# Turning split queries and keys by DMA instead of TensorE in an adjacency attention kernel

## The chip, the cores and the metric

The kernel runs on one core of a Trainium2 chip. Its time is the device time of one execution in microseconds; the time before is the median of three runs. One more execution was taken by the hardware profiler, and its trace is what is read below. Engines: PE is TensorE, PEld its weight loads, DVE VectorE, ACT ScalarE, POOL GpSimd, SP the engine that issues most of the DMAs.

## What is computed

With x of 8192 x 256 and an integer adjacency of 8192 x 8192, the layer is a masked softmax over cosine scores, a weighted sum of the rows of x, and a layer norm:

```python
Qn = normalise(x @ Wq.T)            # 8192 x 128
Kn = normalise(x @ Wk.T)            # 8192 x 128
att = softmax(where(adj > 0, Kn @ Qn.T, -9e15), axis=1)
prop = att @ x                      # rows with no neighbour keep x
h = 0.5 * prop + 0.5 * x
out = layernorm(x + h)              # over the 256 columns, eps 1e-5
```

## The kernel before

The output rows are cut into 16 blocks of 512 (the keys of a block). Each block goes over all 8192 columns in 32 steps of 256 (the queries of a step). In a step, `scores` makes two tiles of 128 queries x 512 keys in PSUM, from keys and queries each split into a high and a low fp16 part (three products a tile). ScalarE takes the exponential (`exps`, L393), VectorE multiplies by the mask (`masks`, L572), ScalarE rounds the result to fp16 (`high`, L388), VectorE takes what is left (`low`, L578), and TensorE adds the product with x into the accumulators two or three steps later. The adjacency comes by DMA as int32 in chunks of two steps into two buffers (`load_adj`, L219, 4 DMAs of 256 KB), ScalarE packs it to bytes (`pack`, L382), VectorE turns it in blocks of 32 (`transpose_mask`, L563).

Block 0 does more: beside its own 32 steps it prepares queries, keys and x for everything that follows. A "half" h, from 0 to 31, is 256 rows of x, two halves to a block of keys; step n prepares half n + 4 or n + 3. For each half, in fp32:

- TensorE `project(h)` (L809) multiplies x^T with both weights into one PSUM bank, rows on the partitions. Halves 1 and 3 have banks of their own; all others from 4 on share `qk_bank`, so project(h) waits until normalise(h-1) has read it.
- ScalarE `square(h)` (L361), VectorE `sum_squares(h)` (L539, L541), GpSimd `inverse_norm(h)` (L314, a power of -0.5), VectorE `normalise(h)` (L547) writes `qkn`.
- TensorE `transpose(h)` (L821) turns `qkn` with four fp32 transposes into `tr_bank`, so that the 128 features are on the partitions.
- `split(h)` makes the high parts on ScalarE (L366 queries, L370 keys) and the low parts on VectorE (L555, L557). Queries of all halves stay in `qh`, `ql` in SBUF. Keys of blocks 0 and 1 stay in `kk`; those of later blocks go by DMA to `k_store` in DRAM (L249, 256 KB every second step, 2 KB a partition) and are loaded one block ahead later on (`load_k`, L275).
- GpSimd also takes the last column off x (`x_less`, L321) and makes the low part of x (`x_low`, L328); ScalarE makes the high part (`x_high`, L375).

Every engine works its queue in the order in which the program writes it. In step n of block 0 the orders are, VectorE: normalise(n+3), split(n+2), masks(n), low(n-1), sum_squares(n+4), transpose_mask every second step; ScalarE: split(n+2), exps(n), high(n-1), pack, square(n+4), x_high(n); GpSimd: x_less(n), inverse_norm(n+4), x_low(n); TensorE: scores(n), half of weighted_0(n-2), project(n+4), the other half, transpose(n+3). SP issues, on even n, the store of k_split and the load of x^T (512 KB); on odd n, the load of x rows (4 DMAs of 128 KB, after x_low(n)) and the next adjacency chunk.

Of the kernel before, what the change touches and what calls it, by code (L numbers as in the profile page):

```python
# [8 lines left out]


def adjacency_attention(nc, x, x_t, adj, w_t_q, w_t_k, out):

# [41 lines left out]
    E_SQ = 23  # L54
    E_OUT = 29
    AHEAD = 4
    EB = 4
    HK = STEP * P
    TOTAL = BLOCKS * STEPS
# [6 lines left out]
    out_tiles = out.rearrange("(q b c t) d -> b q c (t d)", q=QUADS, b=BLOCKS, c=LANES, t=TB)  # L66
    adj_tiles = adj.rearrange("(r b c t) (q x w) -> b x q c t r w",
                              r=QUADS, b=BLOCKS, c=LANES, t=TB, q=QUADS, x=CHUNKS, w=CW)
    k_store = nc.dram_tensor("k_split", (BLOCKS, P, 2 * ROWS), FP16, kind="Internal").ap()

    ctx = ExitStack()
    with ctx:
# [3 lines left out]
        def sem(name):  # L76
            return ctx.enter_context(nc.semaphore(name))
# [6 lines left out]
        qh = sb("qh", [P, N], FP16)  # L84
        ql = sb("ql", [P, N], FP16)
# [36 lines left out]
        xs = [x_row[:], y[:]]  # L122
        sq = acc_s[:, 0, :]
        qkn = acc_s[:, 1, :]
        k_split = [acc_s[:, 2 + u, :].bitcast(FP16) for u in range(2)]

        sums = xt[:].rearrange("p a h c -> p (a h c)").bitcast(FP16)\
                    .rearrange("p (e w k c) -> p e w k c", e=2, w=2, k=4)
# [7 lines left out]
        qk_bank, tr_bank = acc[:, 2, :], acc[:, 3, :]  # L136

        def qk_p(h):
            return acc[:, 0, :] if h in (1, 3) else qk_bank

        def qk_t(h):
            return acc[:, 1, :] if h in (1, 3) else tr_bank

        def bank_users(h):

            return h - 1 if h <= AHEAD else h

        def k_place(h):
            b = h // 2
            return kk[:, b, :] if b < 2 else k_split[b % 2]  # L150

        w_loaded = sem("w_loaded")
        const_set, ident_set = sem("const_set"), sem("ident_set")
# [4 lines left out]
        split_hi, split_lo = sem("split_hi"), sem("split_lo")  # L158
        x_diff, x_hi, x_lo = sem("x_diff"), sem("x_hi"), sem("x_lo")
        k_stored = [sem("k_stored0"), sem("k_stored1")]  # L160

        adj_loaded = [sem("adj_loaded0"), sem("adj_loaded1")]
        k_next = sem("k_next")
# [47 lines left out]
        def _(sp):  # L211
# [31 lines left out]
            for n in range(STEPS):  # L243
                if n % 2 == 0:
                    b = n // 2
                    if b >= 2:

                        sp.wait_ge(split_lo, 2 * b + 2)
                        sp.dma_start(k_store[b], k_split[b % 2]).then_inc(k_stored[b % 2], 16)  # L249
                    if 0 < b and b + 3 < BLOCKS:  # L250
                        sp.wait_ge(projected, 2 * (b + 1) + 2)
                        load_xt(b + 3)
                else:
                    b = n // 2 + 2
                    if b < BLOCKS:
                        sp.wait_ge(x_lo, 2 * (b - 2) + 2)
                        load_x(xs[b % 2], b, xs_loaded[b % 2])
                if n % CHUNK_STEPS == CHUNK_STEPS - 1 and n < STEPS - 1:
                    c = (n + 1) // CHUNK_STEPS + 2
                    sp.wait_ge(adj_packed, CHUNK_STEPS * (c - 1))  # L260
                    load_adj(c // CHUNKS, c % CHUNKS, c % 2)

            for u in range(2):
                sp.wait_ge(k_stored[u], 16 * (BLOCKS // 2 - 1))

            def loads(i, c0):
                for u in range(2):
# [4 lines left out]
            def load_k(nxt):  # L272

                sp.wait_ge(scores_ready, STEPS * (nxt - 1))
                sp.dma_start(kk[:, bass.ds(nxt % 2, 1), :].rearrange("p a n -> p (a n)"), k_store[nxt])\  # L275
                  .then_inc(k_next, 16)


# [78 lines left out]
        def _(act):  # L357
# [3 lines left out]
                nc.scalar.activation(sq, qk_p(h), ACT.Square).then_inc(squared, 1)  # L361

            def split(h):
                b, u = h // 2, h // 2 % 2
                act.wait_ge(transposed, h + 1)
                nc.scalar.copy(qh[:, HK * h:HK * (h + 1)], qk_t(h)[:, 0:HK]).then_inc(split_hi, 1)  # L366
                if b >= 4:
                    act.wait_ge(k_stored[u], 16 * (b // 2 - 1))
                at = HK * (h % 2)
                nc.scalar.copy(k_place(h)[:, at:at + HK], qk_t(h)[:, HK:2 * HK]).then_inc(split_hi, 1)  # L370

            def x_high(h):
                b, t = h // 2, 2 * (h % 2)
# [35 lines left out]
            def copy_z(i):  # L409
                act.wait_ge(z_ready, i + 1)  # L410
                if isinstance(i, int) and i == 0:

                    for u in range(2):
                        act.wait_ge(k_stored[u], 16 * (BLOCKS // 2 - 1))
# [52 lines left out]
            square(3)  # L467
            pack(0, 0, 1)
            for n in range(STEPS):
                if n + 2 < STEPS:  # L470
                    split(n + 2)
                exps(n, n)
                if n > 0:
                    high(n - 1, (n - 1) % EB)
                if n > 1:
                    c = n // CHUNK_STEPS + 1
                    if n % CHUNK_STEPS == 0:
                        act.wait_ge(adj_loaded[c % 2], LOAD * (c // 2 + 1))
# [57 lines left out]
        def _(dve):  # L536
# [6 lines left out]

            def normalise(h):
                dve.wait_ge(rn_ready, h + 1)
                wait(dve, transposed, h)
                nc.vector.tensor_tensor(qkn.rearrange("p (a h) -> p a h", h=H),  # L547
                                        qk_p(h).rearrange("p (a h) -> p a h", h=H),
                                        rn[:].unsqueeze(2).to_broadcast([P, TB, H]), ALU.mult).then_inc(normed, 1)

            def split(h):
                at = HK * (h % 2)

                dve.wait_ge(split_hi, 2 * h + 2)
                nc.vector.tensor_tensor(ql[:, HK * h:HK * (h + 1)], qk_t(h)[:, 0:HK], qh[:, HK * h:HK * (h + 1)],  # L555
                                        ALU.subtract)
                nc.vector.tensor_tensor(k_place(h)[:, ROWS + at:ROWS + at + HK], qk_t(h)[:, HK:2 * HK],  # L557
                                        k_place(h)[:, at:at + HK], ALU.subtract).then_inc(split_lo, 1)

            def transpose_mask(n_c, slot):  # L560
                dve.wait_ge(adj_packed, n_c + CHUNK_STEPS)
# [120 lines left out]
            for n in range(STEPS):  # L682
                if n + 3 < STEPS:
                    normalise(n + 3)
                if n + 2 < STEPS:
                    split(n + 2)
                n_c = n // CHUNK_STEPS * CHUNK_STEPS
                masks(n, n_c, n)
                if n > 0:
                    low(n - 1, (n - 1) % EB)  # L690
                if n + AHEAD < STEPS:
                    sum_squares(n + AHEAD)
                if n % CHUNK_STEPS == CHUNK_STEPS - 1:
                    transpose_mask(n_c + CHUNK_STEPS, n // CHUNK_STEPS % 2 ^ 1)
# [100 lines left out]
        def _(pe):  # L795
            pe.wait_ge(w_loaded, 32)

            def project(h):
                b = h // 2
                if h == 0:  # L800
                    pe.wait_ge(xt_head, 16)
                else:
                    pe.wait_ge(xt_loaded[b % 2], 16 * (b // 2 + 1))
                if h >= 2:
                    pe.wait_ge(normed, bank_users(h))
                for j in range(STEP):
                    at = (2 * (h % 2) + j) * P
                    for d in range(DH):
                        last = nc.tensor.matmul(qk_p(h)[:, 2 * H * j:2 * H * (j + 1)], xt[:, b % 2, d, at:at + P],  # L809
                                                w_t[:, d, :], start=(d == 0), stop=(d == DH - 1))  # L810
                last.then_inc(projected, 1)

            def transpose(h):
# [1 line left out]
                    pe.wait_ge(ident_set, 2)  # L815
                pe.wait_ge(normed, h + 1)
                if h >= 2:
                    pe.wait_ge(split_lo, bank_users(h))
# [8 lines left out]
            def scores(n, m0, s, k_off):  # L827
                wait(pe, exp_done, n - 1)
                for u in range(STEP):
                    at = P * (STEP * m0 + STEP * s + u)  # L830
                    q_hi, q_lo = qh[:, bass.ds(at, P)], ql[:, bass.ds(at, P)]
# [122 lines left out]
            project(3)  # L954
            transpose(2)
            for n in range(STEPS):
                pe.wait_ge(split_lo, max(n + 1, 2))
                scores(n, 0, n, 0)
                if n >= LAG_0:
                    weighted_0(n - LAG_0, (0,))  # L960
# [86 lines left out]
```

## Time and profile before

| | us |
|---|---|
| median of 3 runs | 2074.23 (2073.96 to 2074.90) |
| profiled execution | 2074.97, span 2073.2 |
| TensorE busy | 2049.1 |
| VectorE busy | 1782.0 |
| ScalarE busy | 1718.4 |
| GpSimd busy | 133.9 |

The span is the time from the first to the last instruction on the core. A busy time is the union of an engine's instructions; matmuls are pipelined, and their ends are modelled, so starts tell more than durations. The granted TensorE clock is at or near its full level over the whole span (0.997 in the mean). Block 0 takes about the first 205 us, and GpSimd does nearly all its work there. In times from the trace, the distance from one start to the next on the same engine is what an instruction takes of its queue; the duration shown is a little longer, since one is drained while the next begins.

### The profile page before, as it was taken

The page shows a single profiled execution, that of the slowest core. Times are in us where ns is not written, and L with a number is a line of the kernel's source. Part 1 is how long each engine was busy: PE and PEld are TensorE (multiplying, and loading weights), DVE is VectorE, ACT ScalarE, POOL GpSimd, SP SyncE. Part 2 cuts the span into 40 slices and gives each one's busy share as a digit, 9 for nine tenths or more (in the row PEclk, how much of TensorE's full clock was granted, in tenths as well). Part 3 has the DMA queues.
Part 4 walks back from the last instruction along what each step waited for, and adds up shares of the span by engine and source line. Part 5 has one row for each costly group of instructions (what it writes and reads, how often), then busy time and mean ns, then how long its engine had stood idle before and what let it go on. Part 6 is the DMA issues. An engine that isn't in the chain of part 4 may idle for free.

```text
span 2073.2 us, 35629 instructions
## 1 busy us (share of the span) xinstructions
PE 2049.1 (99%) x11196; PEld 1123.5 (54%) x11196; DVE 1782.0 (86%) x2210; ACT 1718.4 (83%) x2177; POOL 133.9 (6%) x138
## 2 busy tenths in 40 slices
PE   7999999999999999999999999999999999999998
PEld 5555455555555555555555555555555555555676
DVE  6888998988989888898988889898898989889776
ACT  5777888888888888888888888888888888888786
POOL 3545000000000000000000000000000000000000
PEclk9999999999999999999999999999999999999999
DMA  8777777767667676766767667677766767676663
GB/s 185 190 195 182 153 153 152 154 147 146 142 145 155 142 156 145 151 139 146 157 146 149 146 144 151 138 154 152 152 138 141 156 150 150 145 151 142 133 144 70
DMA packets 557407, 310.27 MB, mean 150 GB/s; under 512 B 20272, under 2 KB 545584, under 8 KB 557360
## 3 DMA queue, kind: packets, MB, share of 16 engines
q1 hardware_dynamic: 553744, 301.28, 68.2%
q10 hardware_dynamic: 3616, 8.39, 1.3%
q8 instruction: 26, 0.43, 0.1%
q14 instruction: 21, 0.17, 0.0%
HBM read 297.53 MB, written 12.06 MB: 149 GB/s over the span
## 4 chain that ended last, share of the span: by engine, by line
PE 87%; DVE 7%; issue 2%; POOL 2%; ACT 1%; DMA 1%; ACTq 0%; SPq 0%; POOLq 0%; DVEq 0%
PE acc L897 15%; PE acc L895 15%; PE acc L873 13%; PE sc L834 10%; PE sc L835 10%; PE sc L836 10%; PE acc L911 4%; PE acc L913 3%; PE acc L915 3%; DVE ex L572 3%; DVE pl L578 2%; POOL rn L314 2%; PE acc L926 1%; PE acc L928 1%; PE acc L927 1%
## 5 line engine op out<-in xcount | busy, mean ns | idle before, releaser
L572 DVE SCALAR_TENSOR_TENSOR ex<-mask,ex 128x1024 f32<-128x1024 int8 x512 | 645.4, 1261 | 222.0 <-ACT ex L393 219.5
L393 ACT ACTIVATE ex<-sc 128x1024 f32<-128x1024 f32 x512 | 523.6, 1023 | 287.5 <-PE sc L836 258.9
L578 DVE TENSOR_TENSOR pl<-ex,ph 128x1024 f16<-128x1024 f32 x512 | 625.1, 1221 | 9.4 <-ACT ph L388 9.3
L382 ACT ACTIVATE packed<-raw 128x1024 int8<-128x1024 int32 x512 | 542.1, 1059 | 12.0 <-DMA raw<-adj 12.0
L895 PE MATMUL acc<-ph,xh 128*128 128x512 f16 x1456 | 551.8, 379 | 0.0
L897 PE MATMUL acc<-pl,xh 128*128 128x512 f16 x1456 | 551.8, 379 | 0.0
L388 ACT CAST ph<-ex 128x1024 f16<-128x1024 f32 x512 | 531.6, 1038 | 0.4 <-DVE ex L572 0.4
L834 PE MATMUL sc<-kk,qh 128*128 (+1 forms) x1024 | 389.0, 380 | 0.0
L835 PE MATMUL sc<-kk,qh 128*128 (+1 forms) x1024 | 388.7, 380 | 0.0
L836 PE MATMUL sc<-kk,ql 128*128 (+1 forms) x1024 | 388.6, 379 | 0.0
L897 PEld LDWEIGHTS acc<-pl,xh 128*128 128x128 f16 x1456 | 142.5, 98 | 171.8
L895 PEld LDWEIGHTS acc<-ph,xh 128*128 128x128 f16 x1456 | 142.5, 98 | 171.8
L873 PE MATMUL acc<-ph,xl 128*128 128x256 f16 x728 | 198.4, 273 | 0.0
L563 DVE STREAM_TRANSPOSE mask<-packed 128x512 int32<-128x512 int32 x256 | 180.1, 704 | 1.4 <-ACT packed L382 1.4
L873 PE MATMUL acc<-xt,t_sum 128*128 128x256 f16 x1092 | 178.7, 273 | 0.0
L836 PEld LDWEIGHTS sc<-kk,ql 128*128 128x128 f16 x1024 | 100.4, 98 | 121.3 <-issue 1.0
L835 PEld LDWEIGHTS sc<-kk,qh 128*128 128x128 f16 x1024 | 100.4, 98 | 77.7 <-issue 0.6
L834 PEld LDWEIGHTS sc<-kk,qh 128*128 128x128 f16 x1024 | 100.4, 98 | 77.6 <-issue 0.5
L344 POOL TENSOR_TENSOR rstd<-var_e,minus_half 128x4 f32<-128x4 f32 x15 | 15.1, 1007 | 1803.0 <-DVE var_e L665 1803.0
L911 PE MATMUL acc<-ph,xh 128*128 128x512 f16 x336 | 127.3, 379 | 1.3 <-ACT acc_s L399 1.3
L915 PE MATMUL acc<-ph,xl 128*128 128x512 f16 x336 | 127.3, 379 | 0.0
L913 PE MATMUL acc<-pl,xh 128*128 128x512 f16 x336 | 127.3, 379 | 0.0
(103 smaller groups left out, 2043.3 us busy)
## 6 DMA issues: line engine op xcount, KB each, us to landing
raw<-adj SPq DMA_DIRECT2D x1024, 256.0 KB, 4.5
x_row<-x SPq DMA_DIRECT2D x96, 128.0 KB, 2.5
xt<-x_t SPq DMA_DIRECT2D x15, 512.0 KB, 5.9
out<-y ACTq DMA_DIRECT2D x60, 128.0 KB, 2.4
y<-x SPq DMA_DIRECT2D x32, 128.0 KB, 2.6
k_split<-acc_s SPq DMA_DIRECT2D x14, 256.0 KB, 5.2
kk<-k_split SPq DMA_DIRECT2D x14, 256.0 KB, 2.8
xt<-x_t SPq DMA_DIRECT2D x2, 256.0 KB, 4.3
```

Source lines behind the costliest of these rows:

```text
L382: nc.scalar.activation(packed[:, slot, g * part:g * (part + 1), :], raw[slot][:, g * part:g * (part + 1), :], ACT.Sign).then_inc(adj_packe ...
L388: nc.scalar.copy(ph[:, slot, :], ex[:, slot, :]).then_inc(hi_done, 1)
L393: nc.scalar.activation(ex[:, s % EB, :], sc[:, (s + 1) % 2].rearrange("p a n -> p (a n)"), ACT.Exp, scale=1.0 / SCALE ** 2).then_inc(exp_d ...
L572: nc.vector.scalar_tensor_tensor(both, mask[:, slot, :, STEP * pair:STEP * (pair + 1)].rearrange("p n a -> p a n"), 0.0, both, ALU.is_gt, ...
L578: nc.vector.tensor_tensor(pl[:, slot, :], ex[:, slot, :], ph[:, slot, :], ALU.subtract)\
L834: nc.tensor.matmul(place, q_hi, k_hi, start=True, stop=False)
L835: nc.tensor.matmul(place, q_hi, k_lo, start=False, stop=False)
L836: last = nc.tensor.matmul(place, q_lo, k_hi, start=False, stop=True)
L873: return nc.tensor.matmul(place, features, exps, start=start, stop=last_step, skip_group_check=True)
L895: nc.tensor.matmul(acc[:, f, :], x_hi_f, ph[:, slot, cols], start=False, stop=False, skip_group_check=True)
L897: nc.tensor.matmul(acc[:, f, :], x_hi_f, pl[:, slot, cols], start=False, stop=False, skip_group_check=True)
L911: nc.tensor.matmul(acc[:, f, :], x_hi_f, ph[:, slot, cols], start=(m == 0 and u == 0), stop=False, skip_group_check=True)
```

## The change

From half 4 on (`BY_PE = 4`), the four TensorE transposes of a half and the splits after them are gone. Instead the high and low parts are made with the rows still on the partitions, from `qkn` in SBUF: `row_high` on ScalarE after exps(n), `row_low` on VectorE after low(n-1), both for half n + 3. They write `rows`, in two buffers that take turns. SP then issues two DMAs for each half at the end of its iteration n: one that turns the queries' 128 x 512 fp16 from SBUF to SBUF into the new tile `qq`, and a store of the keys to `k_store`, which now holds rows of 256 fp16 values. `load_k` turns 512 such rows on loading, once a block for blocks 2 to 15. TensorE waits in step n for the turned queries (`q_turned`) instead of for the low part. The bank `tr_bank`, free of transposes from half 4 on, becomes the projection bank of odd halves, so that project(h) waits for normalise(h-2).

```diff
+    BY_PE = 4
-    k_store = nc.dram_tensor("k_split", (BLOCKS, P, 2 * ROWS), FP16, kind="Internal").ap()
+    k_store = nc.dram_tensor("k_split", (BLOCKS, ROWS, 2 * H), FP16, kind="Internal").ap()
...
-        k_split = [acc_s[:, 2 + u, :].bitcast(FP16) for u in range(2)]
+        rows = [acc_s[:, 2 + u, :].bitcast(FP16).rearrange("p (a w j c) -> p a w j c", a=2, w=2, j=STEP) for u in range(2)]
...
         def qk_p(h):
-            return acc[:, 0, :] if h in (1, 3) else qk_bank
+            if h in (1, 3):
+                return acc[:, 0, :]
+            return tr_bank if h >= BY_PE and h % 2 else qk_bank
...
             for n in range(STEPS):
                 if n % 2 == 0:
                     b = n // 2
-                    if b >= 2:
-
-                        sp.wait_ge(split_lo, 2 * b + 2)
-                        sp.dma_start(k_store[b], k_split[b % 2]).then_inc(k_stored[b % 2], 16)
...
+                h = n + 3
+                if BY_PE <= h < STEPS:
+                    sp.wait_ge(row_lo, h - BY_PE + 1)
+                    q_rows = rows[h % 2][:, 0].rearrange("p w j c -> p (w j c)")
+                    sp.dma_start_transpose(qq[:, h].rearrange("p w (j c) -> p (w j) c", j=STEP), q_rows)\
+                      .then_inc(q_turned[h % 2], 16)
+                    sp.dma_start(k_store[h // 2, HK * (h % 2):HK * (h % 2 + 1)].rearrange("(j p) (w c) -> p w j c", j=STEP, w=2),
+                                 rows[h % 2][:, 1]).then_inc(k_stored[h % 2], 16)
...
-                sp.dma_start(kk[:, bass.ds(nxt % 2, 1), :].rearrange("p a n -> p (a n)"), k_store[nxt])\
+                sp.dma_start_transpose(kk[:, bass.ds(nxt % 2, 1), :].rearrange("p a (w n) -> p (a w) n", w=2), k_store[nxt])\
                   .then_inc(k_next, 16)
...
+            def row_high(h):
+
+                act.wait_ge(normed, h + 1)
+                if h >= BY_PE + 2:
+
+                    act.wait_ge(q_turned[h % 2], 16 * ((h - BY_PE) // 2))
+                    act.wait_ge(k_stored[h % 2], 16 * ((h - BY_PE) // 2))
+                nc.scalar.copy(rows[h % 2][:, :, 0], qkn.rearrange("p (j a c) -> p a j c", j=STEP, a=2)).then_inc(row_hi, 1)
...
             for n in range(STEPS):
-                if n + 2 < STEPS:
+                if n + 2 < BY_PE:
                     split(n + 2)
                 exps(n, n)
+                if BY_PE <= n + 3 < STEPS:
+                    row_high(n + 3)
...
+            def row_low(h):
+                dve.wait_ge(row_hi, h - BY_PE + 1)
+                nc.vector.tensor_tensor(rows[h % 2][:, :, 1], qkn.rearrange("p (j a c) -> p a j c", j=STEP, a=2),
+                                        rows[h % 2][:, :, 0], ALU.subtract).then_inc(row_lo, 1)
...
                 if n + 3 < STEPS:
                     normalise(n + 3)
-                if n + 2 < STEPS:
+                if n + 2 < BY_PE:
                     split(n + 2)
                 n_c = n // CHUNK_STEPS * CHUNK_STEPS
                 masks(n, n_c, n)
                 if n > 0:
                     low(n - 1, (n - 1) % EB)
+                if BY_PE <= n + 3 < STEPS:
+                    row_low(n + 3)
...
-                if h >= 2:
-                    pe.wait_ge(normed, bank_users(h))
+                if 2 <= h <= BY_PE:
+                    pe.wait_ge(normed, h - 1)
+                elif h == BY_PE + 1:
+
+                    pe.wait_ge(split_lo, 3)
+                elif h > BY_PE:
+                    pe.wait_ge(normed, h - 1)
...
-                pe.wait_ge(split_lo, max(n + 1, 2))
+                if n < BY_PE:
+                    pe.wait_ge(split_lo, max(n + 1, 2))
+                else:
+                    pe.wait_ge(q_turned[n % 2], 16 * ((n - BY_PE) // 2 + 1))
                 scores(n, 0, n, 0)
...
-                if n + 3 < STEPS:
+                if n + 3 < BY_PE:
                     transpose(n + 3)
```

## Rows read from the trace of the kernel before

**Rows 1.** The page, engines: busy us, share of the span, instructions.

```profile
PE 2049.1 (99%) x11196; PEld 1123.5 (54%) x11196; DVE 1782.0 (86%) x2210; ACT 1718.4 (83%) x2177; POOL 133.9 (6%) x138
```

**Rows 2.** Chain of waits, 101 to 109 us: shares by engine and line.

```profile
by line: POOL rn L314 25.4%; DVE ex L572 22.7%; issue 16.0%; DVE pl L578 14.2%; DVE ql L555 10.3%; DVE acc_s L557 8.3%; DVE ss L539 7.6%; DVE ss_c L541 2.2%; DVE acc_s L547 0.9%
```

**Rows 3.** Timeline of VectorE: start us, duration us, engine, line, operation, out<-in.

```profile
22.93 1.22 DVE L572 SCALAR_TENSOR_TENSOR ex<-mask,ex 128x1024 f32<-128x1024 int8 x1
...
101.72 0.69 DVE L547 TENSOR_TENSOR acc_s<-acc,rn 128x512 f32<-128x512 f32 x1 [1.12 <-POOL rn L314]
102.33 0.41 DVE L555 TENSOR_TENSOR ql<-acc,qh 128x256 f16<-128x256 f32 x1
...
103.00 1.90 DVE L572 SCALAR_TENSOR_TENSOR ex<-mask,ex 128x1024 f32<-128x1024 int8 x1
104.81 1.21 DVE L578 TENSOR_TENSOR pl<-ex,ph 128x1024 f16<-128x1024 f32 x1
105.95 0.67 DVE L539 TENSOR_REDUCE ss<-acc_s 128x4 f32<-128x512 f32 x1
106.66 0.17 DVE L541 TENSOR_SCALAR ss_c<-ss 128x4 f32<-128x4 f32 x1
...
107.95 0.69 DVE L547 TENSOR_TENSOR acc_s<-acc,rn 128x512 f32<-128x512 f32 x1 [0.47 <-POOL rn L314]
```

**Rows 4.** Timeline of GpSimd in the same step.

```profile
101.66 1.16 POOL L328 TENSOR_TENSOR xl<-x_row,xh 128x510 f16<-128x510 f32 x1
102.77 1.04 POOL L321 TENSOR_TENSOR x_row<-x_row 128x510 f32<-128x510 f32 x1
106.91 1.01 POOL L314 TENSOR_TENSOR rn<-ss_c,minus_half 128x4 f32<-128x4 f32 x1 [3.10 <-DVE ss_c L541]
```

**Rows 5.** TensorE: two of the timeline; weight loads of project, 35 to 195 us.

```profile
105.66 0.60 PE L821 MATMUL acc<-ident,acc_s 128*128 128x128 f32 x4
...
106.09 0.38 PE L834 MATMUL sc<-kk,qh 128*128 128x512 f16 x1
...
L809 PEld LDWEIGHTS acc<-t_sum,xt 128*128 128x128 f32 x203 | 36.5, 189 | 14.1 <-issue 9.7 <-DMA xt<-x_t 0.4
```

**Rows 6.** Timeline of ScalarE: the split's first copy, with its wait.

```profile
106.29 0.37 ACT L366 CAST qh<-acc 128x256 f16<-128x256 f32 x1 [0.63 <-PE acc L821]
```

**Rows 7.** Timelines of GpSimd and VectorE at the end of block 0.

```profile
198.18 2.17 POOL L328 TENSOR_TENSOR xl<-x_row,xh 128x510 f16<-128x510 f32 x1 [1.06 <-ACT xh L375]
200.31 2.02 POOL L321 TENSOR_TENSOR x_row<-x_row 128x510 f32<-128x510 f32 x1
...
200.06 1.37 DVE L572 SCALAR_TENSOR_TENSOR ex<-mask,ex 128x1024 f32<-128x1024 int8 x1
201.35 2.05 DVE L578 TENSOR_TENSOR pl<-ex,ph 128x1024 f16<-128x1024 f32 x1
203.33 0.70 DVE L563 STREAM_TRANSPOSE mask<-packed 128x512 int32<-128x512 int32 x1
```

**Rows 8.** Timeline of SP's queue: the store of keys after an adjacency load.

```profile
114.21 0.62 SPq L249 DMA_DIRECT2D k_split<-acc_s  x1
```

**Rows 9.** Windows (last three: clock, DMA share, GB/s); landing of k_split, 98 to 125 us.

```profile
109.90:122.30 12.40, 12.40 (x61) 7.30 (x61) 10.75 (x16) 9.38 (x15) 6.21 (x7) 1.00 0.73 192
...
98.00:105.20 7.20, 7.20 (x36) 4.09 (x35) 6.05 (x9) 5.37 (x10) 3.13 (x3) 1.00 1.00 216
105.20:106.80 1.60, 1.60 (x11) 1.01 (x10) 1.56 (x4) 0.97 (x3) 0.00 (x0) 1.00 1.03 403
...
DMA to landing us min/median/max: 5.1/5.1/5.2
```

**Rows 10.** Later blocks: a wait of ScalarE, the engines' window, landing of adjacency loads.

```profile
ACT packed L382 <- DMA raw<-adj: 0.8, 1, 0.8
...
215.00:2060.00 1845.00, 1840.89 (x10198) 999.85 (x10197) 1599.86 (x1928) 1561.61 (x1944) 27.06 (x30) 1.00 0.69 146
...
raw<-adj SPq DMA_DIRECT2D x950, 256.0 KB, 4.5
```

More of the change, by code:

```diff
@@ L83, in adjacency_attention @@
         t_sum = sb("t_sum", [P, STEPS - PLAIN, 4, P], FP16)
-        qh = sb("qh", [P, N], FP16)
-        ql = sb("ql", [P, N], FP16)
+        qq = sb("qq", [P, STEPS, 2, HK], FP16)
         kk = sb("kk", [P, 2, 2 * ROWS], FP16)
@@ L138, in qk_p @@
         def qk_p(h):
-            return acc[:, 0, :] if h in (1, 3) else qk_bank
+            if h in (1, 3):
+                return acc[:, 0, :]
+            return tr_bank if h >= BY_PE and h % 2 else qk_bank
         def qk_t(h):
             return acc[:, 1, :] if h in (1, 3) else tr_bank
[L144 to L150, printed above, removed]
         w_loaded = sem("w_loaded")
@@ L160, in adjacency_attention @@
         k_stored = [sem("k_stored0"), sem("k_stored1")]
+        row_hi, row_lo, q_turned = sem("row_hi"), sem("row_lo"), [sem("q_turned0"), sem("q_turned1")]
         adj_loaded = [sem("adj_loaded0"), sem("adj_loaded1")]
@@ L261, in _ @@
                     load_adj(c // CHUNKS, c % CHUNKS, c % 2)
+                h = n + 3
[6 more added lines that the diff above has]
+                                 rows[h % 2][:, 1]).then_inc(k_stored[h % 2], 16)
             for u in range(2):
-                sp.wait_ge(k_stored[u], 16 * (BLOCKS // 2 - 1))
+                sp.wait_ge(k_stored[u], 8 * (STEPS - BY_PE))
             def loads(i, c0):
@@ L363, in split @@
             def split(h):
-                b, u = h // 2, h // 2 % 2
                 act.wait_ge(transposed, h + 1)
-                nc.scalar.copy(qh[:, HK * h:HK * (h + 1)], qk_t(h)[:, 0:HK]).then_inc(split_hi, 1)
-                if b >= 4:
-                    act.wait_ge(k_stored[u], 16 * (b // 2 - 1))
+                nc.scalar.copy(qq[:, h, 0, :], qk_t(h)[:, 0:HK]).then_inc(split_hi, 1)
                 at = HK * (h % 2)
-                nc.scalar.copy(k_place(h)[:, at:at + HK], qk_t(h)[:, HK:2 * HK]).then_inc(split_hi, 1)
+                nc.scalar.copy(kk[:, h // 2, at:at + HK], qk_t(h)[:, HK:2 * HK]).then_inc(split_hi, 1)
+            def row_high(h):
[4 more added lines that the diff above has]
+                nc.scalar.copy(rows[h % 2][:, :, 0], qkn.rearrange("p (j a c) -> p a j c", j=STEP, a=2)).then_inc(row_hi, 1)
             def x_high(h):
@@ L413, in copy_z @@
                     for u in range(2):
-                        act.wait_ge(k_stored[u], 16 * (BLOCKS // 2 - 1))
+                        act.wait_ge(k_stored[u], 8 * (STEPS - BY_PE))
+                        act.wait_ge(q_turned[u], 8 * (STEPS - BY_PE))
                 nc.scalar.copy(z.rearrange("p t d -> p (t d)"), sc[:, 0].rearrange("p a n -> p (a n)")).then_inc(z_copied, 1)
@@ L545, in normalise @@
                 dve.wait_ge(rn_ready, h + 1)
-                wait(dve, transposed, h)
+                wait(dve, transposed, min(h, BY_PE))
                 nc.vector.tensor_tensor(qkn.rearrange("p (a h) -> p a h", h=H),
@@ L554, in split @@
                 dve.wait_ge(split_hi, 2 * h + 2)
[L555 to L558, printed above, removed]
+                nc.vector.tensor_tensor(qq[:, h, 1, :], qk_t(h)[:, 0:HK], qq[:, h, 0, :], ALU.subtract)
+                nc.vector.tensor_tensor(kk[:, h // 2, ROWS + at:ROWS + at + HK], qk_t(h)[:, HK:2 * HK],
+                                        kk[:, h // 2, at:at + HK], ALU.subtract).then_inc(split_lo, 1)
+            def row_low(h):
+                dve.wait_ge(row_hi, h - BY_PE + 1)
+                nc.vector.tensor_tensor(rows[h % 2][:, :, 1], qkn.rearrange("p (j a c) -> p a j c", j=STEP, a=2),
+                                        rows[h % 2][:, :, 0], ALU.subtract).then_inc(row_lo, 1)
             def transpose_mask(n_c, slot):
@@ L817, in transpose @@
                 if h >= 2:
-                    pe.wait_ge(split_lo, bank_users(h))
+                    pe.wait_ge(split_lo, h - 1)
                 for a in range(2):
@@ L829, in scores @@
                 for u in range(STEP):
-                    at = P * (STEP * m0 + STEP * s + u)
-                    q_hi, q_lo = qh[:, bass.ds(at, P)], ql[:, bass.ds(at, P)]
+                    at = m0 + s
+                    q_hi, q_lo = [qq[:, at, w, P * u:P * (u + 1)] for w in range(2)]
                     k_hi, k_lo = kk2[:, bass.ds(k_off, ROWS)], kk2[:, bass.ds(k_off + ROWS, ROWS)]
```

## The prediction

> **What bounds the kernel now.** I read the page first: TensorE is busy 99% of 2073.2 us [rows 1]. That is a busy share, and it does not say what sets the pace of block 0, the only block in which this change touches the engines. So I read the chain of waits over one step of block 0 next, and there TensorE does not appear: it is VectorE all the way round, with GpSimd's power between [rows 2]. The reader should see a closed ring: L547 (normalise) -> L555, L557 (split) -> L572 (masks) -> L578 (low) -> L539, L541 (sum_squares) -> POOL L314 (inverse_norm) -> the next L547. By starts of one step [rows 3, 4]: L547 101.72 to 102.33 is 0.61; the two splits to 103.00, 0.67; masks to 104.81, 1.81; low to 105.95, 1.14; sum to 106.66, 0.71; L541 to the start of L314 at 106.91, 0.25; L314 to the next L547 at 107.95, 1.04. The sum is 6.23 us. The only idle time is that behind L314, in which the turning of the mask (L563) is hidden when it falls there.
>
> TensorE's own work in a step is nearly as long, and that makes it look like the bound. It goes through scores, weighted_0, project and transpose with no gap, but its weight loads for project have waited 9.7 us over 160 us of block 0 [rows 5], about 0.4 us a step, for the single projection bank to be read by L547. So two things run at 6.22 us, and the ring is the one that cannot be shortened by taking work from TensorE.
>
> **What is taken from TensorE.** Four transposes a half: first start 105.66, next scores matmul 106.09 [rows 5], 0.43 us. For 28 halves that would be 12.0 us, the obvious gain. With it goes the wait for the one projection bank, under 0.1 us of matmul time a step. TensorE alone would then run at about 5.7 us. But nothing in the ring waits for TensorE, so I cost this at 0: the ring at 6.2 us or more covers it. It would be worth its 12 us only if the ring shrank below 5.8.
>
> **What changes on ScalarE.** Two copies from PSUM of 256 columns go (0.37 us each [rows 6]), one of 512 columns from SBUF comes in their place: as many columns, so I take them as equal. row_high stands after exps and before high(n-1), and needs normalise of the same step. It delays high by about 0.5 us; high then ends about 2.3 us after the inverse norm is ready, while low cannot start before 2.1 us, and by the next part not before about 3. ScalarE has idle time before L366 in each step (0.63 us, [rows 6]). Cost 0.
>
> **What changes on VectorE.** Two splits of 256 columns (0.67 us together) go; row_low of 512 comes, placed after low. Its price: 256 columns take 0.33 us from start to start and 1024 (L578) 1.14 [rows 3], so 512 take 0.60. By counting alone the ring is 0.07 us shorter.
>
> But the order changes, and I think that this decides. The splits stood between normalise and masks, and GpSimd's x_low and x_less run exactly then: L328 from 101.66, L321 from 102.77 to 103.81 [rows 4]. Masks starts at 103.00 inside L321 and takes 1.90 us; L572 alone takes 1.22 us (the one at 22.93 [rows 3]). So 0.67 us of each step are already lost to GpSimd, and the rest of GpSimd's 2.1 us is hidden behind normalise and the splits. How the two engines share is shown by the end of block 0 [rows 7]: x_low starts at 198.18 beside low and takes 2.17 in place of 1.16 us; masks is issued at 200.06 before that x_low ends, and passes with 1.37 us; x_less, issued at 200.31, takes 2.02 in place of 1.04; low, issued at 201.35, takes 2.05 in place of 1.21. They take turns whole instructions at a time, and each engine's next one waits behind the other's. The splits and normalise read PSUM beside GpSimd and are not slowed (0.41 and 0.69 us [rows 3]); row_low reads two SBUF operands, as low does.
>
> The Trainium skill says the same in SBUF — State Buffer, section "SBUF: two separate sides": a VectorE instruction with two SBUF inputs and a GpSimd instruction hold the shared port pair exclusively for a whole instruction. By that rule the ring must grow where VectorE's instructions are brought nearer to GpSimd's; the trace agrees (masks 1.90 against 1.22 us).
>
> The new ring, from the inverse norm ready at R. Normalise to R+0.61. Masks is issued then, but x_low has begun at R-0.06 and lets go after about 1.0 us (masks of 200.06 began its own 1.14 us at 200.21, 0.10 before the next L321). So masks runs R+0.95 to R+2.09, ahead of x_less. Low is issued at R+2.09 behind x_less and takes 1.98 from start to start, as at 201.35: R+4.07. row_low to R+4.67, sum to R+5.38, L541 to R+5.63, L314 to R+6.67. The ring is 6.67 us where it was 6.23: +0.44 us. It runs so while a half is prepared, steps 1 to 27: 27 x 0.44 = +11.9 us. If exps is late and x_less goes first, masks ends at R+3.09 as today and the ring is 6.67 + 0.16. If the turns come out the other way the ring shrinks; that is the rival below. In the last steps of block 0 the transposes and two splits are gone, at most 1 us, which I leave out.
>
> **What is added on the queues.** After the x and adjacency loads of an odd step, SP issues the turn of the queries (128 KB, SBUF to SBUF) and the store of the keys (128 KB in rows of 256 bytes; today 256 KB in rows of 2 KB each two steps). SP waits in order: the x load waits for x_low, the adjacency follows, and the next transfer, today k_split, is issued at 114.21 [rows 8]. That is 6.3 us after R = 107.95, the start of the next L547 [rows 3]. Row_low is long done. Its landing: k_split in this same place lands 5.1 us after issue [rows 9]. Then scores takes 1.5 us and exps 1.0. So for a half of an odd step exps is done 13.9 us after that R, and its masks want it between two rings later plus 0.95 (14.3) and plus 1.9 (15.2). It is in time by 0.4 to 1.3 us if the turn lands like the plain store. Each us beyond adds one to two steps, 14 us in all.
>
> Transfer time: per two steps the 16 engines are busy 0.73 of 12.4 us = 9.05 us [rows 9]. k_split goes, 0.65 us at 403 GB/s. Four transfers of 512 rows of 256 bytes come. Below, they take 0.33 us each (131 KB at 403 GB/s); above, every row costs what a 512-byte adjacency row costs at 216 GB/s, 1.21 us. That makes 9.7 to 13.2 us against 13.3 us of two new rings: hidden, at the upper end barely. No row shows a turn. Its bound below is 0.33 us; above I take the 4.5 us of an adjacency load [rows 10], since a turn may well not stream. I take 1.2, the nearest by row size. What it costs when the cover is gone is a rival.
>
> The Trainium skill differs from itself here: Advanced Engine Details and Errata, section "X-Bar Transpose (TRN2)", has transposing DMAs as fast as plain ones, while VectorE: DVE Perf Modes, section "The three transpose paths", has 1309 ns for one 128x128. An estimate from the latter is 5.2 us for our four, and by it the result would be the slow rival's upper end; by the former the sum above stands. No row of before bears on either.
>
> **Later blocks.** kk is now turned on loading, 256 KB, 14 times, issued once a block between x_row and the adjacency loads, with half a block until its use. The adjacency behind it is already 0.8 us late for ScalarE there, and TensorE takes no harm: it is busy 1840.9 of 1845 us of the later blocks [rows 10]. 1.6 us more (1024 rows at the price above, 2.4, less 0.8) is absorbed in the two-step lead of scores over exps. I take 0; if nothing absorbs it, 14 x 1.6 = 22 us.
>
> **Sum.** The profiled execution took 2074.97 us (its span of 2073.2 and 1.8 around it), 0.7 above the median of three, 2074.23. 2074.97 + 11.9 = 2086.9; I say 2087. A difference of 0.2% (4 us) is about what a measurement of this kernel can tell from none.
>
> **Rivals.**
> - *The turn is slow and the queues become the bound.* With a turn of T us, two steps need 9.05 - 0.65 + 2 x 1.21 + 2T = 10.8 + 2T. It decides from T = 1.25 on. T = 2.4 gives 15.6 us, 7.8 a step, 27 x 1.57 = +42: 2117. T = 4.5 gives 19.8, 9.9 a step, +99: 2174, and the kk loads would begin to hold the adjacency too. For it: rows of 256 bytes, a queue busy 0.73 already, and a landing in time by only 0.4 us. Against it: nothing in the trace. Chance 0.30.
> - *GpSimd's x_less slips behind low and row_low (faster).* If VectorE keeps its turn over instructions issued back to back, x_less falls beside sum_squares, which reads one operand. Then the ring is R+0.95, masks 1.14, low 1.14, row_low 0.60, sum and L541 0.96, L314 1.04 = 5.83: 27 x -0.40 = -10.8 us, 2064; TensorE at 5.7 would just allow it. It decides from the point at which masks, low and row_low pass without one wait. Against it: at 201.35 L578 was caught behind L321 with no gap before it [rows 7]. Chance 0.15.
> - *No change.* The lost turn and the shorter ring cancel, or only some steps lose it: within 4 us. Chance 0.09.
>
> **Numbers.** Forecast 0.46, own range 2079 to 2095. Faster 0.15, same 0.09, slower 0.46 + 0.30 = 0.76. The range reaches down to near the fast rival and up over the slow one's middle: 2066 to 2140; outside remain the last part of the fast rival and turns of over 3 us.
>
> **What would show it.** Steps of block 0: L572's successor at about 1.5 us from issue, low at 2 us instead of 1.21, a ring of 6.67 us from one inverse norm to the next, TensorE idle about 0.9 us a step and no longer waiting in project. If TensorE's scores or VectorE's masks wait for the turned queries, the slow rival is at work. If low stays at 1.21 us and the step is under 6 us, the fast one. Wrong altogether if the step is still 6.22, or if later blocks change by more than 4 us.

## The result

The changed kernel takes 2129.89 us (median of 4 runs, 2128.62 to 2131.47) against 2074.10 us before: ratio 1.027, interval 1.0256 to 1.0284, so +55.8 us. The prediction had the direction right and the size wrong: 2087 forecast, +12 us, with a rival at 2117 to 2174 for another reason than the one found below. All of it is in block 0. The copy of the first block's accumulators starts at 221.5 us before and at 277.9 us after, 56.4 us later; the spans differ by 56.5 us.

Page of the changed kernel, span and engines:

```profile
span 2129.7 us, 35377 instructions
...
PE 2045.5 (96%) x11084; PEld 1112.1 (52%) x11084; DVE 1782.1 (84%) x2182; ACT 1710.7 (80%) x2149; POOL 158.3 (7%) x138
```

Against [rows 1], TensorE's and ScalarE's busy times are down a little, and GpSimd's is up by 24 us with the same 138 instructions: they wait inside their own durations. Chain of waits, 100 to 125 us, shares, then its pieces (start us, us, what):

```profile
by line: DMA k_split<-acc_s 31.7%; SPq L218 17.6%; ACT ph L397 12.5%; SPq L261 10.5%; ACT packed L391 7.7%; issue 6.3%; DVE pl L594 4.9%; POOL rn L317 4.1%; DVE acc_s L559 2.8%; DVE ss L551 2.4%; DVE acc_s L573 2.4%; DVE ss_c L553 0.7%; ACT
...
100.51 0.97 ACT packed L391
...
103.86 1.31 SPq L261
...
105.21 3.83 DMA k_split<-acc_s
...
109.14 0.04 ACT acc_s L379
...
109.67 1.05 ACT ph L397
...
110.74 1.23 DVE pl L594
```

In [rows 2] the chain was a ring of VectorE and GpSimd. Now it leaves the engines: from ScalarE's pack (L391) to SP, which issues the next adjacency load only when pack has freed its buffer (L218), then the turn (L261), then the store of the keys, 3.83 us to its landing, and from there to row_high (L379) on ScalarE. The timelines of VectorE, ScalarE and SP show the two kinds of step that alternate:

```profile
104.89 0.69 DVE L559 TENSOR_TENSOR acc_s<-acc,rn 128x512 f32<-128x512 f32 x1 [1.12 <-POOL rn L317]
105.49 1.56 DVE L588 SCALAR_TENSOR_TENSOR ex<-mask,ex 128x1024 f32<-128x1024 int8 x1
110.74 1.23 DVE L594 TENSOR_TENSOR pl<-ex,ph 128x1024 f16<-128x1024 f32 x1 [3.68 <-ACT ph L397]
...
114.48 0.69 DVE L559 TENSOR_TENSOR acc_s<-acc,rn 128x512 f32<-128x512 f32 x1 [0.47 <-POOL rn L317]
115.09 1.56 DVE L588 SCALAR_TENSOR_TENSOR ex<-mask,ex 128x1024 f32<-128x1024 int8 x1
116.81 1.82 DVE L594 TENSOR_TENSOR pl<-ex,ph 128x1024 f16<-128x1024 f32 x1 [0.15 <-ACT ph L397]
118.55 0.68 DVE L573 TENSOR_TENSOR acc_s<-acc_s 128x512 f16<-128x512 f32 x1
...
121.15 0.69 DVE L559 TENSOR_TENSOR acc_s<-acc,rn 128x512 f32<-128x512 f32 x1 [1.12 <-POOL rn L317]
...
109.14 0.62 ACT L379 CAST acc_s<-acc_s 128x512 f16<-128x512 f32 x1 [5.76 <-DMA k_split<-acc_s]
...
103.86 1.31 SPq L261 DMA_TRANSPOSE qq<-acc_s  x1
105.21 0.69 SPq L263 DMA_DIRECT2D k_split<-acc_s  x1
...
115.53 2.02 POOL L324 TENSOR_TENSOR x_row<-x_row 128x510 f32<-128x510 f32 x1
```

From L559 at 114.48 to the next at 121.15 is 6.67 us: the step that the prediction worked out from [rows 3, 4, 7], with masks at 1.56 us ahead of x_less, x_less at 2.02 and low held at 1.82. But the step before it, 104.89 to 114.48, takes 9.59 us. In it low waits 3.68 us for ScalarE's high, and high stands behind row_high, which waited 5.76 us for a DMA. That wait is `k_stored[h % 2]` in the diff: there are two row buffers, row_high(h) overwrites the one of half h - 2, and the store that reads it was issued last in SP's queue, behind x rows and 1 MB of adjacency.

Waits of 35 to 225 us (who <- for whom: us in total, times, longest):

```profile
ACT acc_s L379 <- DMA k_split<-acc_s: 67.7, 12, 6.5
DVE pl L594 <- ACT ph L397: 44.2, 23, 4.4
...
PE sc L857 <- DMA qq<-acc_s: 21.3, 12, 2.2
```

ScalarE's wait overlaps idle time that it has anyway (it waits for normalise in each step). The 44 us that low loses are what reaches the chain: 23 waits, of which about 12 are the long ones of every second step. Over the whole of block 0 there are 13 such steps, of 9.53 to 10.29 us, 9.78 us in the mean. The scores wait for turned queries too, at most 2.2 us at a time, beside the longer wait. In the later blocks nothing changed: from the copy of the first block's accumulators to the end of the span it is 1851.8 us, and 1851.7 before. The turned load of the keys takes SP 1.29 us to issue where the plain one took 0.37 us, and lands in 3.2 us where the plain one took 2.8.

### The profile page after: what moved, and what is told of

It reads as the page before. It is cut to its first block, busy times and chain, and to the rows that moved or that the text cites. A ratio compares the mean times of both kernels' runs of the same rounds, so it can differ in the third digit from the quotient of the medians.

```text
span 2129.7 us, 35377 instructions
## 1 busy us (share of the span) xinstructions
PE 2045.5 (96%) x11084; PEld 1112.1 (52%) x11084; DVE 1782.1 (84%) x2182; ACT 1710.7 (80%) x2149; POOL 158.3 (7%) x138
## 4 chain that ended last, share of the span: by engine, by line
PE 87%; DVE 3%; DMA 3%; ACT 2%; SPq 2%; issue 1%; POOL 1%; ACTq 0%; POOLq 0%; DVEq 0%
PE acc L918 15%; PE acc L920 15%; PE acc L896 13%; PE sc L857 10%; PE sc L859 10%; PE sc L858 10%; PE acc L934 3%; PE acc L936 3%; PE acc L938 3%; DMA k_split<-acc_s 2%; ACT ph L397 1%; SPq L218 1%; PE acc L949 1%; PE acc L951 1%; PE acc L950 1%
## 5 line engine op out<-in xcount | busy, mean ns | idle before, releaser
L588 DVE SCALAR_TENSOR_TENSOR ex<-mask,ex 128x1024 f32<-128x1024 int8 x512 | 636.3, 1243 | 227.1 <-ACT ex L402 224.6
L594 DVE TENSOR_TENSOR pl<-ex,ph 128x1024 f16<-128x1024 f32 x512 | 633.1, 1237 | 61.7 <-ACT ph L397 61.6
L391 ACT ACTIVATE packed<-raw 128x1024 int8<-128x1024 int32 x512 | 541.9, 1059 | 18.3 <-DMA raw<-adj 18.3
L857 PE MATMUL sc<-kk,qq 128*128 (+1 forms) x1024 | 389.6, 380 | 27.6 <-DMA qq<-acc_s 27.6
L859 PE MATMUL sc<-kk,qq 128*128 (+1 forms) x1024 | 389.9, 381 | 0.0
L858 PE MATMUL sc<-kk,qq 128*128 (+1 forms) x1024 | 389.8, 381 | 0.0
L859 PEld LDWEIGHTS sc<-kk,qq 128*128 128x128 f16 x1024 | 100.5, 98 | 121.7 <-issue 1.5
L857 PEld LDWEIGHTS sc<-kk,qq 128*128 128x128 f16 x1024 | 100.4, 98 | 113.7 <-DMA qq<-acc_s 34.4
L858 PEld LDWEIGHTS sc<-kk,qq 128*128 128x128 f16 x1024 | 100.4, 98 | 79.1 <-issue 0.8
```

The lines of the kernel that those rows point to most:

```text
L391: nc.scalar.activation(packed[:, slot, g * part:g * (part + 1), :], raw[slot][:, g * part:g * (part + 1), :], ACT.Sign).then_inc(adj_packe ...
L588: nc.vector.scalar_tensor_tensor(both, mask[:, slot, :, STEP * pair:STEP * (pair + 1)].rearrange("p n a -> p a n"), 0.0, both, ALU.is_gt, ...
L594: nc.vector.tensor_tensor(pl[:, slot, :], ex[:, slot, :], ph[:, slot, :], ALU.subtract)\
```

## The experiments

Two theories stood at first. A: +12 us is the longer ring, and the rest is row_high waiting for a store issued too late (buffer reuse and order on SP). B, the slow rival of the prediction: the turn itself is slow and the queues are the bound.

**Four row buffers (e1).** They lie in entries 14 to 21 of t_sum, which nothing else uses in block 0.

```diff
-        rows = [acc_s[:, 2 + u, :].bitcast(FP16)... for u in range(2)]
+        RB = 4
+        rows = [t_sum[:, 14 + 2 * u:16 + 2 * u]... for u in range(RB)]
...
-                if h >= BY_PE + 2:
...
-                    act.wait_ge(k_stored[h % 2], 16 * ((h - BY_PE) // 2))
+                if h >= BY_PE + RB:
...
+                    act.wait_ge(k_stored[h % RB], 16 * ((h - BY_PE) // RB))
```

> The changed kernel with four row buffers instead of two (they lie in the part of t_sum that is unused in block 0, each with its own semaphores). Theory A, buffer reuse: of the +56 us, +12 is the longer ring of VectorE and GpSimd (6.67 us a step) and +44 is row_high waiting every second step for the store of half h-2, which SP issues behind an adjacency load. Then row_high waits for no store here, two steps take 13.3 us, and the time is 2086 to 2092. Rival B, the slow turn of the prediction: the queues are the bound, more buffers only move the wait to the scores (waiting for qq), and the time stays at 2110 or more.

Measured 2089.20 us, ratio to before 1.0079 (1.0062 to 1.0096). Theory A, inside its numbers; 40.7 us below the changed kernel. No step is long any more (6.66 to 6.68 us once the pattern has settled, one of 6.81), and row_high waits for no store. VectorE, then the waits of 35 to 200 us:

```profile
112.64 0.69 DVE L556 TENSOR_TENSOR acc_s<-acc,rn 128x512 f32<-128x512 f32 x1 [0.47 <-POOL rn L319]
...
119.31 0.69 DVE L556 TENSOR_TENSOR acc_s<-acc,rn 128x512 f32<-128x512 f32 x1 [1.12 <-POOL rn L319]
...
ACT t_sum L381 <- DVE acc_s L556: 27.2, 21, 2.1
...
PE sc L858 <- DMA qq<-t_sum: 19.2, 11, 2.0
```

**A plain copy in place of the turn (e7).**

```diff
-                    sp.dma_start_transpose(qq[:, h].rearrange("p w (j c) -> p (w j) c", j=STEP), q_rows)\
+                    sp.dma_start(qq[:, h].rearrange("p w n -> p (w n)"), q_rows)\
```

> The changed kernel, with the turn of the queries replaced by a plain SBUF to SBUF copy of the same 128 KB (the queries of halves 4 to 31 are then not turned, so the scores are other numbers). Theory A: the wait is for the store's place in the queue and for its landing, so the time falls only by what the turn adds to issue and landing, at most 1 us per two steps, 14 us in all: 2116 to 2130. Rival B (a slow turn): the time falls to 2085 to 2100.

Measured 2132.49 us (2126.99 to 2137.70), ratio 1.0296 (1.0276 to 1.0316): 2.5 us above the range of theory A, and nothing is won, which rules out B. ScalarE's row_high waits as long as before:

```profile
108.49 0.62 ACT L379 CAST acc_s<-acc_s 128x512 f16<-128x512 f32 x1 [5.63 <-DMA k_split<-acc_s]
```

**Two buffers, turn and store issued first (e2).** Only the order on SP changes: the block with the turn and the store goes from the end of iteration n to its head.

```diff
             for n in range(STEPS):
+                h = n + 3
+                if BY_PE <= h < STEPS:
+                    ... (turn and store, moved here)
                 if n % 2 == 0:
```

> The changed kernel with two buffers, but SP issues the turn and the store at the head of its iteration n, ahead of the x, xt and adjacency loads. Theory A: the store of an odd step is issued about 5 us earlier and finds an idle queue, lands before row_high needs the buffer, and the time is 2086 to 2092, with two steps at 13.3 us. Rival B: the order does not change the work of the queues, so the time stays above 2110.

Measured 2084.22 us, ratio 1.0056 (1.0039 to 1.0073): theory A, 1.8 us below its range, and slightly better than four buffers. On SP's queue the turn of an odd step is now issued at 109.93, when the transfers ahead of it are nearly done (DMA share 0.95 up to 110 us, 0.17 in the us after):

```profile
109.93 1.23 SPq L247 DMA_TRANSPOSE qq<-acc_s  x1
111.20 0.67 SPq L249 DMA_DIRECT2D k_split<-acc_s  x1
112.94 1.73 SPq L213 DMA_DIRECT2D x_row<-x  x4
114.71 2.70 SPq L218 DMA_DIRECT2D raw<-adj  x4
```

**Both (e3).** Four buffers, and the turn and the store issued first.

> Both: four buffers and the early issue. Theory A: the two mend the same wait, so together they give no more than the better of them: the ring of VectorE and GpSimd at 6.67 us is left, and the time is 2085 to 2088. If it comes out below 2080, the ring is not what holds a step at 6.67 us. Rival B: above 2110.

Measured 2084.00 us, ratio 1.0056 (1.0039 to 1.0073), +11.4 us on the 2072.59 measured beside it. So 2084 is what the change costs without its queue trouble; it is 1 us below the range expected. The 5.2 us between this and four buffers alone are not in the steps, which are 6.67 us in both: the ring covers the 19.2 us for which TensorE's scores wait there. They arise at the end of block 0. With four buffers alone the scores of the last step wait for the last turn, with no ring left to cover it, and the copy of the accumulators starts at 236.1 us instead of 231.5 here. TensorE of e1:

```profile
216.75 0.39 PE L858 MATMUL sc<-kk,qq 128*128 128x512 f16 x1 [3.71 <-DMA qq<-t_sum]
```

The next question is whether the ring of 6.67 us is held by the port shared with GpSimd, as the prediction said.

**x_less left out (e4).** On e3; a memset of one column stands in its place, so the last column is not taken off x.

> Four buffers and early issue (e3), and GpSimd's x_less (1.04 us alone, 2.02 us in the changed kernel) is left out: the last column is not taken off x, a one-column memset stands in its place. Theory A (the port is what holds the ring at 6.67 us): low falls from 1.82 to 1.21 us, masks stays at 1.56, the ring falls by 0.84 to 5.8 us and the time by about 23 us against e3: 2061. Rival C (the ring is 6.67 us for another reason, such as ScalarE or the exponentials): the time stays within 4 us of 2084.

Measured 2068.00 us, ratio 0.9979 (0.9969 to 0.9988): 16 us less than e3, not 23. VectorE:

```profile
112.47 0.69 DVE L561 TENSOR_TENSOR acc_s<-acc,rn 128x512 f32<-128x512 f32 x1 [1.12 <-POOL rn L319]
113.08 1.56 DVE L590 SCALAR_TENSOR_TENSOR ex<-mask,ex 128x1024 f32<-128x1024 int8 x1
114.79 1.23 DVE L596 TENSOR_TENSOR pl<-ex,ph 128x1024 f16<-128x1024 f32 x1 [0.15 <-ACT ph L404]
...
118.54 0.69 DVE L561 TENSOR_TENSOR acc_s<-acc,rn 128x512 f32<-128x512 f32 x1 [0.47 <-POOL rn L319]
...
PE acc L838 <- DMA xt<-x_t: 12.1, 8, 2.1
```

Low is 1.23 us again with nothing else changed: it was x_less that held it. The Trainium skill states in SBUF — State Buffer, section "SBUF: two separate sides", that a VectorE instruction with two SBUF inputs and a GpSimd instruction that reads SBUF share a port pair, and that the one that starts first holds it for its whole length. These rows agree (low 1.82 us behind x_less, 1.23 without it), and one pair of instructions in e8 below does not. The ring is 6.07 us, not 5.8: low also waits for high, and a new bound appears, x^T landing late for project (12.1 us; the mean step is 6.22). The queues' share over 100 to 160 us of this run is 0.96, against 0.73 over a stretch of before [rows 9].

**Three other orders.** The first (e5) is e3 with low behind row_low and sum_squares, just ahead of the inverse norm; the second (e8) is e3 with sum_squares ahead of low and row_low, and square ahead of row_high; the third (e6) is the kernel before with sum_squares ahead of low. The diff is that of e5 against e3.

```diff
-                if n > 0:
-                    low(n - 1, (n - 1) % EB)
                 if BY_PE <= n + 3 < STEPS:
                     row_low(n + 3)
                 if n + AHEAD < STEPS:
                     sum_squares(n + AHEAD)
+                if n > 0:
+                    low(n - 1, (n - 1) % EB)
```

> e3 with row_low, sum_squares and then low on VectorE; ScalarE as in e3. x_less is then met by row_low instead of low, and low is issued just ahead of the inverse norm. If low and the inverse norm hold each other up (both read SBUF, low with two operands), the inverse norm starts about 1 us later and the ring is 6.4 to 6.7 us: 2077 to 2084. If they do not, the ring is 5.7 us or less: 2056 to 2062.

> e3 with sum_squares ahead of low on VectorE (x_less then falls beside an instruction with one SBUF operand) and square ahead of row_high on ScalarE; normalise now waits for row_low of the half before, which reads qkn. Theory A: low is back at 1.21 us, the inverse norm runs beside low and row_low, the ring falls below TensorE's 5.7 to 5.8 us a step, and the time is 2056 to 2062, faster than before by 11 to 17 us. Rival D: the inverse norm on GpSimd is held by low in turn, the ring stays at 6.2 or more and the time at 2072 or more.

> The kernel before with one thing changed: sum_squares ahead of low on VectorE. Theory A: the ring of before (6.22 us) loses up to the 1.1 us that VectorE waits for the inverse norm, but TensorE, with its transposes still in, has 6.1 us a step, so no more than 0.1 us a step is won: 2069 to 2074. If it comes out near 2060, TensorE's 6.1 us was misread and the change is not needed for the gain.

Measured: e5 2085.59 us (ratio 1.0061, 1.0046 to 1.0076), e8 2086.68 us (1.0069, 1.0055 to 1.0083), e6 2078.04 us (1.0027, 1.0017 to 1.0036). All missed the gain, and e6 is slower than the kernel before, where 2069 to 2074 was expected. The step of e5 is 6.68 us, as its text allows if low and the inverse norm hold each other up, and its time is 1.6 us above that range. In e5 and e6 low is issued a moment ahead of the inverse norm, and the inverse norm takes 1.91 instead of 1.01 us. VectorE and GpSimd of e6:

```profile
112.27 1.22 DVE L578 TENSOR_TENSOR pl<-ex,ph 128x1024 f16<-128x1024 f32 x1
...
112.44 1.91 POOL L314 TENSOR_TENSOR rn<-ss_c,minus_half 128x4 f32<-128x4 f32 x1 [2.36 <-DVE ss_c L541]
```

In e8 the inverse norm had started 0.48 us ahead of low, and neither was slowed (1.01 and 1.23 us), so not every overlap of the two engines costs. From low to low the step takes 6.67 us again, but by another ring: its chain goes low, weighted_0, project, square, row_high, high, low, because square now stands ahead of high on ScalarE.

```profile
by line: PE acc L834 26.1%; DVE pl L592 24.7%; ACT ph L399 14.3%; ACT t_sum L381 9.1%; issue 8.9%; PE acc L878 8.9%; PE acc L879 6.5%; PE acc L880 6.5%; ACT acc_s L366 0.7%; ACTq L201 0.3%; ACTq L398 0.3%
```

**x_less on ScalarE.** GpSimd only negates the last column of two rows, and ScalarE adds it as a bias. The whole result is computed. e9 is e3 with this, and with x^T ahead of the turn on even steps; e11 is e3 with that order of SP alone; e10 is the kernel before with the moved x_less; e12 is e9 with square right behind high.

```diff
-                nc.gpsimd.tensor_tensor(two[:, :, 0:DF], two[:, :, 0:DF], two[:, :, DF:D].to_broadcast([P, 2, DF]),
-                                        ALU.subtract).then_inc(x_diff, 1)
+                nc.gpsimd.tensor_scalar(x_neg[:, h % 2, :], xs[b % 2][:, t:t + 2, DF], -1.0, None, ALU.mult)
...
+                for u in range(2):
+                    nc.scalar.activation(xs[b % 2][:, t + u, 0:DF], xs[b % 2][:, t + u, 0:DF], ACT.Identity,
+                                         bias=x_neg[:, h % 2, u:u + 1]).then_inc(x_diff, 1)
```

> Four buffers and the early issue (x^T now ahead of the turn on even steps), and x_less moved from GpSimd to ScalarE (two activations with a bias of the negated last column; GpSimd only negates two columns). The whole result is computed. Theory A: as with x_less left out, low is at 1.21 us and the ring is 6.07 us a step, ScalarE has about 2 us a step to spare for the 0.8 us it takes over, and without the late x^T the time is 2062 to 2069, faster than before by 4 to 10 us. Rival E: ScalarE becomes the bound or low now waits for high, and the time is 2072 or more.

> e3 with x^T issued ahead of the turn on even steps, and nothing else. The ring of 6.67 us has the project wait for x^T covered, so Theory A expects no difference from e3: 2082 to 2085.

> The kernel before with the same move of x_less to ScalarE, TensorE transposes and all. Masks is no longer held (1.22 us instead of 1.90) and the ring of before falls to about 5.6 us, so TensorE's own 6.13 us a step is the bound: 2070 to 2073. If Theory A holds for e9, e9 is faster than this by 3 to 8 us, which is what the turned rows are worth once the ring is out of the way. If this one is as fast as e9, the change is worth nothing even then.

> e9 with square moved on ScalarE from behind pack to right behind high, so that it no longer stands behind the two x_less activations. Theory A: in e9 the ring had moved to ScalarE (normalise, row_high, high, x_less, pack, square, sum: 6.7 us), with square early it goes back to VectorE's own 6.07 us or a little less, and the time is 2062 to 2069: faster than before by 4 to 10 us and than the before kernel with the same move (2071) by 2 to 8. Rival E: a further wait (project behind low of two steps before, or high) keeps the step at 6.4 us or more, and the time at 2075 or more.

Measured: e9 2087.39 us (1.0062, 1.0048 to 1.0076); e11 2085.14 us (1.0053, 1.0038 to 1.0069), no different from e3; e10 2071.00 us against 2074.11 beside it (0.9986, 0.9977 to 0.9995), inside its range; e12 2073.03 us (0.9999, 0.9990 to 1.0008). e9 missed: low ran free at 1.23 us, but sum_squares waited for square, which had come to stand behind x_less and pack. e12 takes that wait away and is level with before, still short of the 2062 to 2069 expected. A usual step of it is 6.10 us; in a few steps project waits for x^T, and the longest of them takes 7.57 us. VectorE of e12, a usual step, then TensorE's waits, 35 to 200 us:

```profile
119.21 0.69 DVE L568 TENSOR_TENSOR acc_s<-acc,rn 128x512 f32<-128x512 f32 x1 [0.29 <-POOL rn L323]
119.82 1.56 DVE L597 SCALAR_TENSOR_TENSOR ex<-mask,ex 128x1024 f32<-128x1024 int8 x1
121.53 1.23 DVE L603 TENSOR_TENSOR pl<-ex,ph 128x1024 f16<-128x1024 f32 x1 [0.15 <-ACT ph L410]
...
125.31 0.69 DVE L568 TENSOR_TENSOR acc_s<-acc,rn 128x512 f32<-128x512 f32 x1 [1.15 <-POOL rn L323]
...
PE acc L845 <- DMA xt<-x_t: 11.1, 7, 2.3
PE acc L889 <- DVE pl L603: 1.9, 3, 0.9
```

The mean of the last 24 steps is 6.20 us, just before's 6.22. Nor is the usual step of 6.10 us shorter than in e10, which keeps the transposes and has 6.08 over the same 24: in e12 masks still takes 1.56 us beside x_low, and low waits 0.15 us for high, while in e10 masks comes behind the splits and takes 1.21 us. So with the ring loosened the turned rows still win nothing measurable. e10 is the only complete version below before, by 0.14%.

## Why the prediction was right or wrong

**What bounds the kernel: right.** Taking 0.43 us a step from TensorE won nothing; in an undisturbed step it now waits 0.89 us, where about 0.9 was forecast.

**The longer ring: right, and its size.** Forecast 6.67 us a step; the undisturbed steps after and nearly all steps of four buffers are 6.66 to 6.68. Forecast +11.9 us; with the queue trouble removed +11.4 (e3). That x_less held low was shown by leaving it out. Low is done with its turn at R + 4.07, as forecast, although it first waits 0.15 us for high; x_less covers that wait, and only with x_less gone does it count.

**"Cost 0" for row_high on ScalarE: wrong, and this is the step that failed.** The prediction weighed the copy's length and its place, and said that it needs normalise of the same step. It did not follow the waits on k_stored and q_turned, which stand in the diff. They were never laid over SP's order, although the other half of that calculation was made: the next transfer after an adjacency load is issued 6.3 us after R [rows 8] and lands some 5 us later [rows 9]. The store comes 1.3 us after the turn. Counted for the buffer instead of for the scores it runs thus: for a half h of an odd step the store is issued at R + 6.3 + 1.3 and lands after 3.8, R + 11.4; row_high(h + 2) wants the buffer at normalise two steps on from the half's own, which is the very next L547 after R, at R + 6.67. Late by about 4.7 us every second step. Measured: the store is issued at 105.21 and has landed at 109.04, 4.15 us behind the start of normalise at 104.89; ScalarE waits 5.76 us, part of which it would have been idle anyway, and the step is 9.59 instead of 6.67 us. The 13 long steps exceed 6.67 us by 3.11 in the mean, 40 us together, and four buffers win 40.7.

**The turn in time for the scores by 0.4 to 1.3 us: slightly wrong.** In four buffers alone the scores do wait, 19.2 us in 11 waits. The ring covers these; only the wait for the last turn reaches the end, with about 5 us. The turn lands 4.7 us after issue (median of 28), where 5.1 was assumed, but SP needs 1.31 us to issue it where a plain transfer takes 0.63. The sign that the prediction named for the slow rival, scores waiting for turned queries, therefore appeared without that rival being at work.

**The turn's own speed: the assumption held.** A plain copy in its place changes nothing. In the later blocks a turned load of 256 KB lands in 3.2 us where a plain one took 2.8. The figure of the Trainium skill's VectorE: DVE Perf Modes, section "The three transpose paths", would make that load (eight squares of 128) 10.5 us as an estimate; the measurement decides against it here. The Trainium skill's rule in Advanced Engine Details and Errata, section "X-Bar Transpose (TRN2)", that such transfers are as fast as plain ones, agrees within 0.4 us.

**Later blocks at 0: right.** ScalarE waits 18.3 us for adjacency over the run instead of 12.0, and none of it reaches the chain.

**The rivals.** The slow rival gave a time near the measured one (2117 to 2174) by a mechanism that was not at work, and that the measured time lies inside the stated range of 2066 to 2140 is owed to that rival alone: it is luck. The queues were full only while the loads of an odd step ran (DMA share 1.1 to 1.5 from 103.8 to 109.1 us, 0.02 from 112.0 to 115.6), and their share is 0.60 to 0.83 over stretches of 20 to 25 us from 35 to 240 us; a single buffer was late. The fast rival failed as the prediction's own rows said it would: low takes 1.82 us, held by x_less.

The sum of the parts, from the traces: from the first normalise to the last it is 182.5 us before, 194.1 in e3 and 234.2 after, so +11.6 for the ring and +40.1 for the buffer reuse. From the last normalise to the copy of the accumulators it is 26.5 us before and 31.5 after, +5.0, where the scores wait 4.40 us for the last turn. Behind that wait they follow each other in 0.43 instead of 0.22 us, at a granted clock of 0.50 (256 to 262 us), the lower of its two levels. Together that is 56.7 us, and the spans differ by 56.5.

## What to carry to other kernels

For every wait that a diff adds, write down who signals it and when that one is issued in its own queue. A buffer handed to a DMA is busy until the landing, and the landing counts from the place in the issuing queue, not from when the data is ready. Two buffers are enough only if the store goes out ahead of the long loads: here a reordering of SP's queue alone was worth 45.7 us, the wait at the end of the block included. Then look at what the new instructions are moved next to: taking the two PSUM-reading splits away put masks, low and x_less side by side, and cost 0.44 us a step although VectorE had no more work than before.

## What the runs showed of the hardware

- A four-column inverse norm on GpSimd takes 1.01 us, but 1.91 us when VectorE's low (two SBUF operands, 1.22 us) is issued 0.17 us ahead of it (e6); when it starts 0.48 us ahead of low, both keep their times (1.01 and 1.23, e8).
- A GpSimd instruction of two columns takes 0.21 us beside the PSUM splits (e10) and 1.20 us behind masks (e12, from 120.27 to 121.47, where masks ran from 119.82 to 121.38): even so small an instruction waits for the end of the large one.
- A turning DMA costs SP 1.22 to 1.34 us of issue time (28 of them, 128 KB) against 0.63 for a plain one of that size; its landing is no later than a plain copy's (median 4.7 against 4.9 us in the same place).
